# Two graph layers on one core: rows of five blocks kept turned in PSUM, edge one-hots made by ScalarE, x split piece by piece, column statistics taken in the network

## What was changed

In `gates` the ring of turned rows in PSUM is five blocks instead of three. In `sum_edges` the one-hots are made by ScalarE instead of VectorE: ten activations take the distance of each tile's destinations from an iota (Abs of bias minus iota), spread over four pairs, and one takes ReLU(1 - distance) for all ten tiles. In `prepare` x is loaded in seven pieces, and for each piece VectorE adds b2 (GpSimd did), forms the high and low parts with ScalarE and the first term of the sums, ahead of the work on the indices; the pieces are stored as they come. The column statistics of x1 are taken block by block in the network, one block late, instead of in a loop of `make_tables`.

```diff
+            "stats": sb("stats", [P, CC, NB, 6]),
...
-        loaded, x_loaded = n.sem("loaded"), n.sem("x_loaded")
+        loaded, x_loaded = n.sem("loaded"), [n.sem(f"x_loaded{q}") for q in range(NB // SEED)]
...
-            sp.dma_start(acc[:, :, 0:C], a["x"].rearrange("(b p) c -> p b c", p=P)).then_inc(x_loaded, 16)
+            table = dram["x_plus_b2"].rearrange("(b p) c -> p b c", p=P)
+            for q in range(QS):
+                blocks = slice(q * SEED, (q + 1) * SEED)
+                sp.wait_ge(low_ready, q + 1)
+                sp.dma_start(table[:, blocks, 0:C], high[:, q % 2]).then_inc(xb_stored[q % 2], 16)
+                sp.dma_start(table[:, blocks, C:2 * C], acc[:, blocks, C:2 * C]).then_inc(xb_stored[q % 2], 16)
...
-            table = dram["x_plus_b2"].rearrange("(b p) c -> p b c", p=P)
-            for q in range(QS):
-                blocks = slice(q * SEED, (q + 1) * SEED)
-                sp.wait_ge(low_ready, q + 1)
-                sp.dma_start(table[:, blocks, 0:C], high[:, q % 2]).then_inc(xb_stored[q % 2], 16)
-                sp.dma_start(table[:, blocks, C:2 * C], acc[:, blocks, C:2 * C]).then_inc(xb_stored[q % 2], 16)
...
-            pool.wait_ge(loaded, 96)
-            pool.wait_ge(x_loaded, 16)
-            for q in range(QS):
-                blocks = slice(q * SEED, (q + 1) * SEED)
-                nc.gpsimd.tensor_tensor(acc[:, blocks, C:2 * C], acc[:, blocks, 0:C],
-                                        b2[:].unsqueeze(1).to_broadcast([P, SEED, C]), ALU.add).then_inc(xb_ready, 1)
...
         @block.scalar
         def _(act):
-            act.wait_ge(loaded, 96)
             for q in range(QS):
                 blocks = slice(q * SEED, (q + 1) * SEED)
-                act.wait_ge(acc_ready, q + 1)
+                act.dma_start(acc[:, blocks, 0:C], a["x"].rearrange("(b p) c -> p b c", p=P)[:, blocks, :]
+                              ).then_inc(x_loaded[q], 16)
+            act.wait_ge(loaded, 96)
+
+            def hidden_of_none(q):
+                act.wait_ge(xb_stored[q % 2], q // 2 * 32 + 32)
+                nc.scalar.activation(acc[:, q * SEED:(q + 1) * SEED, C:2 * C],
+                                     b1[:].unsqueeze(1).to_broadcast([P, SEED, C]), ACT.Relu)
+
+            for q in range(QS):
+                blocks = slice(q * SEED, (q + 1) * SEED)
                 if q >= 2:
-                    act.wait_ge(xb_stored[q % 2], q // 2 * 32)
+                    hidden_of_none(q - 2)
+                act.wait_ge(xb_ready, q + 1)
                 nc.scalar.activation(high[:, q % 2].bitcast(F32R), acc[:, blocks, C:2 * C], ACT.Copy
                                      ).then_inc(high_ready, 1)
-            for k in range(2):
-                act.wait_ge(xb_stored[k], (QS + 1 - k) // 2 * 32)
-            for q in range(QS):
-                nc.scalar.activation(acc[:, q * SEED:(q + 1) * SEED, C:2 * C],
-                                     b1[:].unsqueeze(1).to_broadcast([P, SEED, C]), ACT.Relu)
+            for q in range(QS - 2, QS):
+                hidden_of_none(q)
...
+            then(v.tensor_scalar(eps[:], eps[:], 1.0, None, ALU.add))
+
+            def low_parts(q):
+                blocks = slice(q * SEED, (q + 1) * SEED)
+                v.wait_ge(high_ready, q + 1)
+                v.wait_ge(acc_ready, q + 1)
+                v.tensor_tensor(acc[:, blocks, C:2 * C].bitcast(F32R), acc[:, blocks, C:2 * C], high[:, q % 2], ALU.subtract
+                                ).then_inc(low_ready, 1)
+
+            for q in range(QS):
+                blocks = slice(q * SEED, (q + 1) * SEED)
+                v.wait_ge(x_loaded[q], 16)
+                v.tensor_tensor(acc[:, blocks, C:2 * C], acc[:, blocks, 0:C],
+                                b2[:].unsqueeze(1).to_broadcast([P, SEED, C]), ALU.add).then_inc(xb_ready, 1)
+                if q:
+                    low_parts(q - 1)
+                v.wait_ge(xb_ready, q + 1)
+                v.scalar_tensor_tensor(out=acc[:, blocks, 0:C], in0=acc[:, blocks, 0:C], scalar=eps[:, 0:1],
+                                       in1=acc[:, blocks, C:2 * C], op0=ALU.mult, op1=ALU.add).then_inc(acc_ready, 1)
+            low_parts(QS - 1)
...
-            v.wait_ge(x_loaded, 16)
-            then(v.tensor_scalar(eps[:], eps[:], 1.0, None, ALU.add))
-            v.wait_ge(xb_ready, QS)
-            for q in range(QS):
-                blocks = slice(q * SEED, (q + 1) * SEED)
-                v.scalar_tensor_tensor(out=acc[:, blocks, 0:C], in0=acc[:, blocks, 0:C], scalar=eps[:, 0:1],
-                                       in1=acc[:, blocks, C:2 * C], op0=ALU.mult, op1=ALU.add).then_inc(acc_ready, 1)
-            for q in range(QS):
-                blocks = slice(q * SEED, (q + 1) * SEED)
-                v.wait_ge(high_ready, q + 1)
-                v.tensor_tensor(acc[:, blocks, C:2 * C].bitcast(F32R), acc[:, blocks, C:2 * C], high[:, q % 2], ALU.subtract
-                                ).then_inc(low_ready, 1)
...
+        gaps = n.sb("gaps", [P, THIRD, P])
+        one = n.sb("one", [P, 1])
...
+            def distances(i, q, tiles):
+                third = i * 6 + q
+                if 0 in tiles and (not isinstance(third, int) or third):
+                    act.wait_ge(hot_ready, third)
+                for t_ in tiles:
+                    ins = nc.scalar.activation(gaps[:, t_, :], iota[:], ACT.Abs, scale=-1.0,
+                                               bias=near[:, bass.ds(third * THIRD + t_, 1)])
+                if THIRD - 1 in tiles:
+                    ins.then_inc(gaps_ready, 1)
+
+            def one_hots(i, q):
+                third = i * 6 + q
+                if not isinstance(third, int) or third >= 2:
+                    act.wait_ge(summed, (third - 1) * RING)
+                    act.wait_ge(hot_stored[q % 2], (i * 3 + q // 2) * 16)
+                act.wait_ge(gaps_ready, third + 1)
+                nc.scalar.activation(hot[:, q % 2], gaps[:], ACT.Relu, scale=-1.0, bias=one[:, 0:1]
+                                     ).then_inc(hot_ready, 1)
...
+                    q, at = u // RING + 1, u % RING
+                    if at < 4:
+                        distances(i, q, range(at * 3 - at // 3, min(at * 3 + 3 - at // 2, THIRD)))
+                    if at == 3:
+                        one_hots(i, q)
+
+            act.wait_ge(ones_set, 1)
+            distances(0, 0, range(THIRD))
+            one_hots(0, 0)
...
-            def one_hots(i, q):
-                third = i * 6 + q
-                if not isinstance(third, int) or third >= 2:
-                    v.wait_ge(summed, (third - 1) * RING)
-                    v.wait_ge(hot_stored[q % 2], (i * 3 + q // 2) * 16)
-                v.tensor_copy(put_near[:, q % 2], near[:, bass.ds(third * THIRD, THIRD)]).then_inc(near_put, 1)
-                v.wait_ge(near_put, third + 1)
-                v.tensor_tensor(hot[:, q % 2], iota[:].unsqueeze(1).to_broadcast([P, THIRD, P]),
-                                put_near[:, q % 2].unsqueeze(2).to_broadcast([P, THIRD, P]),
-                                ALU.is_equal).then_inc(hot_ready, 1)
...
-                    if u % RING == RING - 2:
-                        one_hots(i, u // RING + 1)
...
+            def node_stats(b):
+                v.wait_ge(x1_stored, b + 2)
+                for c in range(CC):
+                    v.bn_stats(t["stats"][:, c, bass.ds(b, 1), :].rearrange("p b s -> p (b s)"),
+                               acc[:, bass.ds(b, 1), C + c * P:C + (c + 1) * P].rearrange("p b c -> p (b c)"))
...
             def body(b, last=False):
                 hidden(b, 1)
                 if not last:
                     hidden(b + 1, 0)
                 output(b, last)
+                if not isinstance(b, int) or b:
+                    node_stats(b - 1)
...
-            with v.Fori(0, NB // 6) as i:
-                for k in range(6):
-                    b = i * 6 + k
-                    for c in range(CC):
-                        v.bn_stats(stats[:, c, bass.ds(b, 1), :].rearrange("p b s -> p (b s)"),
-                                   acc[:, bass.ds(b, 1), C + c * P:C + (c + 1) * P].rearrange("p b c -> p (b c)")
-                                   ).then_inc(stats_done, 1)
             for c in range(CC):
-                v.bn_stats(stats[:, c, NB - 1, :], acc[:, NB - 1, C + c * P:C + c * P + LAST]).then_inc(stats_done, 1)
-            v.wait_ge(stats_done, CC * NB)
+                v.bn_stats(t["stats"][:, c, NB - 1, :], acc[:, NB - 1, C + c * P:C + c * P + LAST]).then_inc(stats_done, 1)
+            v.wait_ge(stats_done, CC)
             v.wait_ge(loaded, 16 * LD)
             for c in range(CC):
-                ins = v.bn_aggr(mv[:, c, :], stats[:, c, :, :].rearrange("p b s -> p (b s)"))
+                ins = v.bn_aggr(mv[:, c, :], t["stats"][:, c, :, :].rearrange("p b s -> p (b s)"))
...
-    LOADS, TURNS = SEED, 3
+    LOADS, TURNS = SEED, 5
```

(10 more changed lines are left out.)

## The program it belongs to

```python
# x (6250, 256); src, dst (206250,) sorted by dst, with a self loop for each node; edge_attr_64 (206250, 64)
def _L0_gnn_ref(x, edge_index, edge_attr, eps, ...):          # H = 1024
    e = jax.nn.relu(ea @ ee_w1 + ee_b1) @ ee_w2 + ee_b2       # 64 -> 256 -> 256; ea is zero on one more loop per node
    agg = jax.ops.segment_sum(x[src] + e, dst, num_segments=n)
    h = (1.0 + eps) * x + agg
    h = jax.nn.relu(_ln(h @ w1 + b1, g1, be1))                # 256 -> 1024
    h = jax.nn.relu(_ln(h @ w2 + b2, g2, be2))                # 1024 -> 1024
    return jax.nn.relu(_ln(x + h @ w3 + b3, bn_g, bn_b))      # 1024 -> 256

def _L1_gnn_ref(feat, src, dst, iw, ow, ...):
    mean, var = jnp.mean(feat, axis=0), jnp.var(feat, axis=0) # per column, over all nodes
    h = (feat - mean) * jax.lax.rsqrt(var + EPS) * gamma + beta
    feat_in, feat_out = h @ W_in + b_in, h @ W_out + b_out
    a_in = jax.ops.segment_sum(feat_in[src] * iw[:, None], dst, num_segments=N)
    a_out = jax.ops.segment_sum(feat_out[dst] * ow[:, None], src, num_segments=N)
    xi = jnp.concatenate((a_in, a_out), axis=1) @ W_x2i + b_x2i
    hh = h @ W_h2h
    i_i, i_n = jnp.split(xi, 2, axis=1)
    h_i, h_n = jnp.split(hh, 2, axis=1)
    input_gate, new_gate = jax.nn.sigmoid(i_i + h_i), jnp.tanh(i_n + h_n)
    return new_gate + input_gate * (h - new_gate)

x = _layernorm(x + _L0_gnn_ref(x, ...), axis=-1)
x = _layernorm(x + _L1_gnn_ref(x, src, dst, ...), axis=-1)
```

## Where the time went without the edit

| what | us |
|---|---|
| median of 3 runs (6873.01 to 6888.67) | 6885.29 |
| the profiled execution / its span | 6888.08 / 6886.3 |
| busy: TensorE / VectorE / ScalarE / GpSimd | 5864.0 / 4913.4 / 2263.9 / 3446.3 |
| idle of TensorE before its sums of terms (L582), all of the first edge sum | 281.2 |
| idle of GpSimd before its gathers of terms (L544) | 648.7, of it 443.1 issue |
| first instructions of: `sum_edges` / `make_tables` | 162.0 / 3787.5 |

### One profiled run, no edit

One profiled execution on the slowest core, in us unless ns is written; L12 is line 12 of the kernel. 1 busy time (PEld: TensorE's weight loads), 2 busy tenths in 40 slices (PEclk: granted clock), 3 DMA queues, 4 the chain that ended last, 5 costly groups with the idle time before them and its releaser, 6 DMA issues. The chain is left out here.

```text
span 6886.3 us, 107612 instructions
## 1 busy us (share of the span) xinstructions
PE 5864.0 (85%) x27431; PEld 3523.9 (51%) x27431; DVE 4913.4 (71%) x9899; ACT 2263.9 (33%) x4792; POOL 3446.3 (50%) x3259
## 2 busy tenths in 40 slices
PE   0888888888888879999999689999999999998676
PEld 0444444444444445555555356666666666666332
DVE  6889999999899954444444677777777878776233
ACT  1222222332222223333333044444444444443111
POOL 1777777777777720000000077777777777774000
PEclk9999999999999989999999799999999999999888
DMA  4888888888888840000000556565656656555111
GB/s 164 251 255 256 258 259 258 255 256 257 257 253 261 259 134 5 5 5 5 5 5 5 181 178 182 174 184 175 181 167 184 186 172 186 166 177 137 53 42 33
DMA packets 625564, 1106.48 MB, mean 161 GB/s; under 512 B 129763, under 2 KB 403366, under 8 KB 624934
## 3 DMA queue, kind: packets, MB, share of 16 engines
q0 software_dynamic: 207360, 637.22, 31.5%
q1 hardware_dynamic: 364118, 352.52, 16.1%
q10 hardware_dynamic: 53712, 112.61, 5.0%
HBM read 942.97 MB, written 159.03 MB: 160 GB/s over the span
## 5 line engine op out<-in xcount | busy, mean ns | idle before, releaser
L1518 POOL DMA_INDIRECT sum_rows<-feat_in,sum_index x1620 | 1763.8, 1089 | 2062.2 <-DMA sum_index<-in_src 1504.7
L544 POOL DMA_INDIRECT sum_terms<-x_plus_b,sum_index x1620 | 1653.3, 1021 | 648.7 <-issue 443.1
L1545 PE MATMUL sum_ps_out<-sum_part,sum_near 128*128 128x512 f32 (+1 forms) x2808 | 1266.5, 574 | 54.9 <-ACT sum_part L1626 41.4
L582 PE MATMUL sum_ps<-sum_terms,sum_hot 128*128 128x512 f32 x3240 | 1000.2, 431 | 281.2 <-DMA sum_terms<-x_plus_b,sum_index 213.7
L1668 DVE SCALAR_TENSOR_TENSOR sum_rows<-sum_rows,sum_iw,sum_high 128x256 fp32r<-128x256 f32 x1620 | 672.8, 480 | 466.0 <-ACT sum_high L1618 465.1
L1618 ACT ACTIVATE sum_high<-sum_rows,sum_iw 128x256 fp32r<-128x256 f32 x1620 | 681.9, 496 | 895.2 <-DMA sum_rows<-feat_in,sum_index 854.4
L652 ACT ACTIVATE sum_terms<-sum_ps_h 128x512 fp32r<-128x512 f32 x812 | 485.6, 598 | 1435.2 <-PE sum_ps_h L567 1433.3
L582 PEld LDWEIGHTS sum_ps<-sum_terms,sum_hot 128*128 128x128 f32 x3240 | 569.9, 193 | 597.8 <-issue 262.5
L1535 PEld LDWEIGHTS sum_ps_part<-sum_right,sum_left 128*128 128x128 f32 x5292 | 681.0, 194 | 258.0 <-issue 149.2
L1535 PE MATMUL sum_ps_part<-sum_right,sum_left 128*128 128x128 f32 x5292 | 726.5, 280 | 86.0 <-DVE sum_right L1681 84.9
L1681 DVE TENSOR_SCALAR sum_right<-iota,sum_record 128x128 f32<-128x128 f32 x2646 | 756.1, 366 | 0.0
(11 more groups left out here) (226 smaller groups left out, 6777.1 us busy)
## 6 DMA issues: line engine op xcount, KB each, us to landing
hot<-sum_hot SPq DMA_DIRECT2D x162, 640.0 KB
sum_hot<-hot ACTq DMA_DIRECT2D x324, 320.0 KB
sum_near<-feat_out SPq DMA_DIRECT2D x702, 128.0 KB, 2.7
sum_attr<-in_edge_attr SPq DMA_DIRECT2D x324, 160.0 KB, 4.9
sum_terms<-x_plus_b,sum_index POOLq DMA_INDIRECT x1620, 3.7
sum_rows<-feat_in,sum_index POOLq DMA_INDIRECT x1620
acc<-in_x SPq DMA_DIRECT2D x1, 6272.0 KB, 26.8
x_plus_b<-prep_high SPq DMA_DIRECT2D x7, 896.0 KB, 4.4
```

Source lines behind the costliest of these rows:

```text
L544: pool.indirect_dma_start(out=terms[:, r, j, 0, :, :].rearrange("p h c -> p (h c)"), out_offset=None, in_=dram["x_plus_b2"], in_offset=bas ...
L582: mm = nc.tensor.matmul(ps[:], hot[:, (u // RING) % 2, 2 * (u % RING) + j, :], terms[:, r, j, :, half, :].bitcast(F32R), start=v + j + hal ...
L1518: pool.indirect_dma_start(out=rows[:, r, j, :], out_offset=None, in_=dram["feat_in"], in_offset=bass.IndirectOffsetOnAxis(ap=index[:, g // ...
L1545: mm = nc.tensor.matmul(ps_out[:, k, 0:size, :].rearrange("p j n -> p (j n)"), near[:, c % WIN, k * P:(k + 1) * P], part[:, c % 2, 0:size, ...
```

## Timing with the edit

New time over old: 0.9637, so faster.

The changed kernel takes 6633.25 us (median of 4 runs, 6623.48 to 6642.52) where the kernel before took 6885.43 us: a ratio of 0.9637, 95% interval 0.9617 to 0.9657, or 252 us less.

| stage, us | before | after | difference |
|---|---|---|---|
| preparation | 162.0 | 127.0 | -35.0 |
| first edge sum | 2320.3 | 2325.8 | +5.5 |
| far edges (no work here) | 8.4 | 8.2 | -0.2 |
| network | 1296.8 | 1296.6 | -0.2 |
| tables | 176.2 | 152.4 | -23.8 |

A forecast was written before the change was run, and what follows sets the result against it. Gates were to be left with TensorE's own 5.78 us per block, the first edge sum with GpSimd's gathers filling 81 of 86 us. 165 + 40 + 23 + 50 - 3 = 275 us less: 6610 us, range 6515 to 6715.

The forecast's parts named there:

- the gates: Gates stage: five buffers end TensorE's 2.64 us wait per block; 124 us over 47 blocks, up to 180, taken as 165.
- the first edge sum: First edge sum: 8.9 us of one-hots off VectorE return at most 5 to 6 us per body; taken as 50 us less.
- The preparation: Preparation: GpSimd's addition and about 25 us of stretched operations go, stores move under VectorE's passes; about 40 us less.
- The column statistics: Tables stage: column statistics leave it, 23 us less; in the network they fall into VectorE's slack, 0 to 5 us more.
- The other side: First edge sum: ScalarE's new work delays every pair 0.4 us, 810 pairs cost 320 us, kernel 6980 us; slower 0.04.

## Afterwards

### Why the prediction was right, and which of its steps missed

The forecast was 6610 us, 275 us less, in a range from 6515 to 6715; measured were 6633 us, 252 us less. The main cause of the gain is the gates stage: with five instead of three buffers of turned rows in PSUM TensorE no longer waits for VectorE there, and the stage takes 201 us less. The direction and the range held. Two terms of the sum were off, in opposite ways: the gates gave 36 us more than forecast, and the first edge sum gave nothing where 50 us were forecast. That the total came within 23 us is in part luck, as these two errors largely cancel.

**The main cause: the gates.** The forecast was that TensorE's wait of 2.64 us in each block comes from the order on VectorE (the mixing of block b stands behind the bias addition of block b+1, so it follows the next product), that it closes over three buffers and not over five, and that this is worth 165 us of a possible 124 to 180. The mechanism was right. With three buffers put back into the changed kernel the gates stage went from 300.5 to 499.9 us and the kernel to 6825 us; with three buffers and the mixing placed first, the stage took 297.3 us and the kernel 6609 us. By the ratios to the kernel before, the three buffers alone cost 199 us. So about 200 of the 252 us come from the end of that wait, and a swap of two calls gives the same as two more buffers. The size was too small by 36 us. The waits were worth 121.5 us, nearly as forecast (124). The rest, 79.4 us, is TensorE's busy time, 356.3 us before and 276.9 us after for the same 784 matmuls: the granted clock was 0.83 before and 0.96 after. This is the term that was sized too small. The two blocks that the forecast looked at took 10.12 and 8.42 us, 1.70 us apart. Its 165 us is what comes out if half of the 47 blocks are of the slow kind (124 + 40), and its upper end of 180 us if 33 of them are. In the trace before, 41 of the 47 steps from one turning to the next took 10.0 to 10.1 us and six took 8.4 to 8.6 us, so the slow kind is the usual one:

```profile
6600.49 0.41 PE L1915 MATMUL gates_ps_t<-ident,acc 128*128 128x128 f32 x2 [2.64 <-DVEq L1988]
6610.61 0.41 PE L1915 MATMUL gates_ps_t<-ident,acc 128*128 128x128 f32 x2 [2.64 <-DVEq L1988]
6620.73 0.41 PE L1915 MATMUL gates_ps_t<-ident,acc 128*128 128x128 f32 x2 [2.64 <-DVEq L1988]
```

**The miss: the first edge sum.** Here the one-hot matrices of the edges' destinations moved from VectorE to ScalarE. The forecast gave 50 us for it (they are 8.9 us of VectorE's time in each pass over 60 tiles of edges, which takes 86 us). The step that failed is that a lighter VectorE would let GpSimd wait less. The stage went from 2320 to 2326 us. With the old function put back into the changed kernel the ratio to the kernel before was 0.9638 against 0.9637, and with no engine making one-hots at all the stage took 2317 us. So neither VectorE's load nor ScalarE's new one held it. What could be won was in one small load: GpSimd stood still for its indices for 103 us in all (127 us in the kernel before), and the load of 5 KB that brings them was issued behind two loads of 160 KB each. With that load issued ahead of them the stage fell from 2326 to 2207 us and the kernel to 6502 us. The forecast had the row in hand, 5.6 us of idle time of GpSimd per 86 us, released by the index DMA; it counted that time as what a lighter VectorE could give back, when it was time spent on the load itself. The Trainium skill, page "DMA: Bandwidth & Descriptors", section "Queues, rings and completion order", says that on each DMA engine descriptors are consumed in ring order. The traces agree as far as they show it: an index load issued behind the two loads of edge attributes let GpSimd go on 6.25 us after its issue, and the total wait fell from 103.3 to 11.5 us when it was issued first, of which, by my estimate, at most 61 us is due to the issue being 1.6 us earlier. The wait for a free buffer fell too, from 101.5 to 56.3 us; why is not shown. The remaining 2207 us are mostly GpSimd's own: 1669 us of gathers and 451 us of gaps between them. What a faster TensorE side would still give was not tried.

**The preparation.** Forecast 40 us less, measured 35 us less (162.0 to 127.0). The two reasons given, stores that no longer stand at the end and short operations no longer slowed by GpSimd's additions, both show in the trace, though no run took them apart. The stores now run under VectorE's passes, and the operations on 54 columns fell from 3.88 us beside GpSimd's additions to 0.25 us and less without them. The forecast gave about 25 us for the six of them, but they took only 23.3 us in all, of which 22 us went. The Trainium skill, page "SBUF — State Buffer", section "Who interferes with whom", says that VectorE's copies, casts and scalar operations can enter a mode in which they and GpSimd lock each other out for a whole instruction. The traces agree: GpSimd's additions took 3.96 us each, and six short operations of VectorE beside them 3.88 us each. Another part of the missing 5 us is seen at the start: x is now loaded from the first microsecond on, beside the small loads, and VectorE begins at 16.08 instead of 12.37 us. That the one delays the other was not tested.

**The column statistics.** Forecast 23 us less in the tables and 0 to 5 us more in the network; measured 23.8 us less and no change of the network (1296.8 to 1296.6 us). VectorE's 27 us of statistics there (96 at 0.28 us) cost the network nothing, as they run beside TensorE's work.

**The other side.** The price named for a slower kernel was that ScalarE's new work delays the ReLUs of the edge sum by 0.4 us for each pair of tiles, 320 us in all. It did not come: the stage with ScalarE's work and the one without differ by 8.5 us over 810 pairs, about as much as the same code differed between kernels.

### What to carry to other kernels

When an engine waits for a buffer, read in which order the engine that frees it does its work: a call that waits for the next product, placed ahead of the one that frees the last buffer, closes the loop, and swapping the two can be worth as much as more buffers. Before work is moved off a busy engine, follow the idle time of the engine with the least slack to its releaser; here it named a 5 KB load, whose issue position alone was worth 119 us, while moving 246 us of VectorE's work was worth nothing that could be measured. And price gaps of TensorE by the granted clock of the stretch as well as by their length, and count how often the slow kind of block comes before you price it.

### What the hardware showed that was not expected

In the gates of the kernel before, idle gaps of TensorE of 2.64 us, one in each block, went with a granted clock of 0.83 over the stage (0.83 in a block of 10.12 us, 0.99 in the next one of 8.42 us), and cost 79 us on top of the 121 us of the gaps. With the gaps gone, by two more buffers or by the other order alone, the clock was 0.96 to 0.97. The two levels can be told by the weight loads of one kind in the kernel before, 0.19 us at 2.4 GHz and 0.34 us at 1.2 GHz:

```profile
6641.86 0.19 PEld L1928 LDWEIGHTS gates_ps_g<-gates_w_h,gates_h_t 128*128 128x128 f32 x1 [0.24 <-issue]
6642.30 0.34 PEld L1928 LDWEIGHTS gates_ps_g<-gates_w_h,gates_h_t 128*128 128x128 f32 x1 [0.25 <-issue]
```

Here the longer loads begin some 1.3 us after TensorE had begun to work again at 6640.97. It is not always so: two blocks on, the first weight loads after the gap are already slow, and the two turning matmuls with them take 0.66 us instead of 0.41:

```profile
6640.94 0.20 PEld L1915 LDWEIGHTS gates_ps_t<-ident,acc 128*128 128x128 f32 x2 [3.44 <-issue]
...
6659.47 0.29 PEld L1915 LDWEIGHTS gates_ps_t<-ident,acc 128*128 128x128 f32 x2 [3.44 <-issue]
```

And taking away 96 of the 590 MB that the first edge sum moves gave 70 us, less than moving one 5 KB load to the front gave.
